# A scan kernel: D times x and the rows' normalisation at other slots of GpSimd's order, the row stores at another slot of SyncE's

**Profiler page.** The page is one execution under the profiler, slowest core; times in us unless marked ns, Lnnn a source line. Parts: engine busy times, 40 slices in busy tenths (PEclk is TensorE's granted clock), DMA queues, the critical chain, the costliest instruction groups (busy, mean ns, idle before and its releaser), DMA issues. The chain is left out here.

```text
span 2782.5 us, 50775 instructions
## 1 busy us (share of the span) xinstructions
PE 2601.6 (93%) x16812; PEld 2385.8 (86%) x16812; DVE 2393.9 (86%) x3391; ACT 2250.7 (81%) x5074; POOL 2135.8 (77%) x2237
## 2 busy tenths in 40 slices
PE   5899999999999999999999999999999976899992
PEld 4899999999999999999999999999999975677762
DVE  2999999999999999999999999999999997221224
ACT  5999999999999999999999999999999962111113
POOL 0788888888888888888888888888888883334314
PEclk9999999999999999999999999999999987999996
DMA  1222222222222222222222222222222222134226
GB/s 61 75 78 77 81 73 80 79 75 80 77 78 82 77 77 77 76 80 76 77 82 75 80 75 80 82 74 79 78 75 79 72 78 92 43 98 104 60 49 253
DMA packets 145746, 225.65 MB, mean 81 GB/s; under 512 B 37836, under 2 KB 84684, under 8 KB 144332
## 3 DMA queue, kind: packets, MB, share of 16 engines
q1 hardware_dynamic: 123044, 188.95, 22.4%
q0 software_dynamic: 9216, 12.59, 2.5%
q10 hardware_dynamic: 13224, 20.86, 2.2%
HBM read 189.27 MB, written 33.05 MB: 80 GB/s over the span
## 5 line engine op out<-in xcount | busy, mean ns | idle before, releaser
L785 POOL TENSOR_TENSOR H<-H,CB 128x640 f32<-128x640 f32 (+1 forms) x832 | 1218.4, 1476 | 199.8 <-DVE H L610 199.7
L610 DVE TENSOR_TENSOR_SCAN H<-DA,PM 128x704 f32<-128x704 f32 (+1 forms) x832 | 1308.8, 1593 | 0.0
L514 ACT ACTIVATE DA<-DT,SM 128x160 f32<-128x160 f32 (+1 forms) x3328 | 1107.1, 422 | 1.6 <-POOL DT L747 0.3
L820 PE MATMUL YB<-H,ID 128*128 128x160 f32 (+1 forms) x6656 | 1044.0, 309 | 0.4 <-POOL H L785 0.4
L820 PEld LDWEIGHTS YB<-H,ID 128*128 128x128 f32 x6656 | 982.2, 191 | 16.5 <-issue 11.2
L579 DVE TENSOR_TENSOR PM<-PM,BB 128x640 f32<-128x640 f32 (+1 forms) x832 | 672.4, 808 | 0.0
L377 ACT ACTIVATE DA<-DA 128x2560 f32<-128x2560 f32 (+1 forms) x206 | 477.9, 2320 | 1.7
L826 PE MATMUL PAZ<-XN,RB 128*128 128x160 f32 x1664 | 254.4, 306 | 0.1
L836 PEld LDWEIGHTS PAZ<-XB,CD 128*128 128x128 f32 x1664 | 237.5, 188 | 16.8
L845 PE MATMUL PAZ<-XC,RB 128*128 128x160 f32 x1664 | 247.8, 302 | 3.3 <-DVE XC L647 3.3
L1285 POOL DMA_INDIRECT YA<-YS,IG x48 | 75.2, 1566 | 221.3 <-ACT YS L1116 209.7
(11 more groups left out here) (157 smaller groups left out, 2790.3 us busy)
## 6 DMA issues: line engine op xcount, KB each, us to landing
BB<-Bd SPq DMA_DIRECT2D x208, 320.0 KB, 3.4
CB<-Cd SPq DMA_DIRECT2D x208, 320.0 KB, 3.2
W<-in_w ACTq DMA_DIRECT2D x16, 1024.0 KB
XT<-in_xT SPq DMA_DIRECT2D x52, 160.0 KB, 2.2
XR<-in_xp SPq DMA_DIRECT2D x208, 40.0 KB
X2d<-VV SPq DMA_DIRECT2D x208, 40.0 KB
YA<-VV SPq DMA_DIRECT2D x208, 40.0 KB
HI<-YA SPq DMA_DIRECT2D x6, 1024.0 KB, 10.0
```

The source lines that it names most:

```text
L514: eng.activation(DA[:, c0 + k0:c0 + k1, :, a, m, 1:11].rearrange("p c b t -> p b c t"), DT[:, j % 2, a].rearrange("p b (c t) -> p b c t", ...
L610: eng.tensor_tensor_scan(H[:, q % 3, u, 0:n], decays(c, g)[:, u], DBX(u)[:, 0:n], 0.0, ALU.mult, ALU.add).then_inc(s_scan, 1)
L785: eng.tensor_tensor(h, h, cb, ALU.mult).then_inc(s_hc, 1)
L820: mm = eng.matmul(yv, ID[:], hv[:, :, :, n, 0:w], start=False, stop=n == 15)
```

**Starting point.**

- median of 3 runs: 2787.14 us (2784.71 to 2788.21)
- the profiled execution's own time: 2784.63 us
- its span in the trace: 2782.5 us
- mean granted TensorE clock: 0.976
- busy over the span: PE 2601.6 (93%), PEld 2385.8 (86%), DVE 2393.9 (86%), ACT 2250.7 (81%), POOL 2135.8 (77%)

**Reference program.**

```python
xc = silu(conv1d(rmsnorm(x) @ W_in_x.T) + conv_b)          # 512 channels
dt = soft_clamp(softplus(xc @ W_dt.T + b_dt), 0.001, 0.1, 0.5)
def step(h, ...):                                          # over 1024 time steps
    h = h * dA_t + dB_t * x_t[:, :, None]
    nrm = sqrt(sum(h * h)); fac = min(20 / (nrm + 1e-8), 1)
    h = where(t % 10 == 0, h * fac, h)
    y = einsum('bdn,bn->bd', h, C_t) + D_param * x_t       # D times x
x1 = x + scale * ((y * silu(gate)) @ W_out.T)
x = layernorm(x + x1)                                      # the rows' normalisation
logits = x @ w_router
x = layernorm(x + experts(x, top2(softmax(logits))))
```

**Modification.** D times x moves from ahead of the product of slot 5 to behind the product of slot 7. The normalisation moves from behind the product of slot 14 to behind that of slot 3 of the next iteration. SyncE issues the eight row stores at slot 6, not at slot 2.

```diff
@@ -323,7 +323,7 @@
                         lg_written(eng, j)
                         eng.wait_ge(s_gt, 2 * NB)
                         eng.dma_start(early.lg, LGd[:, 0:8 * EARLY]).then_inc(s_el, 16)
-                    if s == 2 and ok(i - 2):
+                    if s == 6 and ok(i - 2):
                         j = i - 2
 
                         eng.wait_ge(s_x2, 2 * (j + 1))
@@ -720,16 +720,6 @@
                 for s in range(16):
                     r, u = s // 4, s % 4
                     q = 4 * i + r
-                    if s == 5 and ok(i + 1):
-                        j = i + 1
-                        if j >= 2:
-                            eng.wait_ge(s_ys, 12 * (j - 2) + 10)
-                        eng.wait_ge(s_xc, j + 1)
-                        eng.tensor_tensor(DX[:, j % 2, :, :, 1:21], XC[:, j % 2],
-                                          PV[:, 2, :].unsqueeze(2).unsqueeze(3).to_broadcast([128, 4, 8, 20]),
-                                          ALU.mult).then_inc(s_dx, 1)
-                        if j > 0:
-                            eng.tensor_copy(DX[:, j % 2, :, :, 0:1], DX[:, 1 - j % 2, :, :, 20:21]).then_inc(s_dxh, 1)
                     if s == 8 and ok(i + 2) and ok(i + 3):
                         j = i + 2
                         eng.wait_ge(s_cv, 2 * (j + 1))
@@ -783,9 +773,9 @@
                             eng.wait_ge(s_cb[q % 2], one(q))
                         eng.wait_ge(s_scan, 4 * q + u + 1)
                         eng.tensor_tensor(h, h, cb, ALU.mult).then_inc(s_hc, 1)
-                    if s == 14 and ok(i - 1):
-
-                        j = i - 1
+                    if s == 3 and ok(i - 2):
+
+                        j = i - 2
                         eng.wait_ge(s_mv, 2 * (j + 1))
                         eng.tensor_scalar(NM[:], MVR[:, :, 0], -1.0, 0.0, ALU.mult, ALU.add).then_inc(s_ve, 1)
                         eng.tensor_scalar(SD[:], MVR[:, :, 1], 1.0, 1e-5, ALU.mult, ALU.add).then_inc(s_ve, 1)
@@ -795,6 +785,16 @@
                         for g in range(2):
                             eng.tensor_scalar(VV[:, g], VV[:, g], NM[:, g:g + 1], SD[:, g:g + 1],
                                               ALU.add, ALU.mult).then_inc(s_x2, 1)
+                    if s == 7 and ok(i + 1):
+                        j = i + 1
+                        if j >= 2:
+                            eng.wait_ge(s_ys, 12 * (j - 2) + 10)
+                        eng.wait_ge(s_xc, j + 1)
+                        eng.tensor_tensor(DX[:, j % 2, :, :, 1:21], XC[:, j % 2],
+                                          PV[:, 2, :].unsqueeze(2).unsqueeze(3).to_broadcast([128, 4, 8, 20]),
+                                          ALU.mult).then_inc(s_dx, 1)
+                        if j > 0:
+                            eng.tensor_copy(DX[:, j % 2, :, :, 0:1], DX[:, 1 - j % 2, :, :, 20:21]).then_inc(s_dxh, 1)
 
         def tensor_program(eng):
             def y_sum(q, n0, n1):
```

**Estimate beforehand.** The prediction took VectorE, busy throughout the long stage, to bound the kernel, with 0 us change in steady-state iterations and 0.4 us gained in the drain: 2787.1 - 0.4 = 2786.7 us, range 2783.0 to 2790.5 us.

**After the run.** New time over old: 0.9958, so close to no change.

| | before | after |
|---|---|---|
| median | 2786.76 us (2784.71 to 2788.21, 5 runs) | 2774.96 us (2772.09 to 2776.38, 5 runs) |
| the profiled execution's own time, its span | 2784.63, 2782.5 us | 2774.83, 2772.7 us |
| VectorE busy | 2393.9 us | 2382.4 us |
| `DT` times `XC`, 104 instructions | 63.6 us | 51.8 us |

The ratio is 0.9958, 95% interval [0.9944, 0.9973]: 11.8 us faster by the medians, 7.5 to 15.6 us by the interval. The forecast was 2786.7 us, no change beyond the noise, with a range of 2783.0 to 2790.5.

A forecast was written before the change was run, and what follows sets the result against it.

The forecast's parts named there:

- VectorE sets the pace in the long stage: From 500 to 1500 us, VectorE was taken as the limit: busy 1000.00 of 1000.00 us, GpSimd 883.09.
- The change does not touch VectorE's instructions, so it can only matter if it makes VectorE wait, or in the drain: VectorE's instructions and their number stay the same; steady-state iterations were to change by 0 us.
- GpSimd's work fits the two idle gaps: In GpSimd's quarter two, idle places of 2.58 us take 2.46 us of work; quarter three at most 0.2 us later.
- the carry has 0.86 us of slack: Tightest GpSimd hand-over to VectorE: CAR ends at 1220.79, its copy starts at 1221.65; a 0.2 us lag is absorbed.
- The row stores are safe at the later slot: Row stores start some 8 us later, with most of a quarter left before the next block overwrites the rows.
- About 0.4 us, at most 0.56 us, come back in the drain: In the drain, the last product no longer follows a normalisation, for which TensorE's weight load waited 0.56 us; 0.4 us subtracted.
- The slower end: GpSimd jitter over 1 us delays VectorE 0.3 us in 52 blocks, adding 16 us; slower by over 0.2%: chance 0.08.

**Why the prediction was wrong.**

The main cause of the gain: VectorE's product `DT` times `XC`, which reads both inputs from SBUF, no longer starts while a GpSimd product is reading SBUF. Its 104 instances took 63.6 us before and 51.8 us after, 11.8 us less; the medians differ by 11.8 us, with an interval of 7.5 to 15.6 us. In the old order, with that product left out and a maximum with one input from PSUM in its place, the kernel took 2774.06 us where the kernel before, run beside it, took 2788.84 us. The new order with the same replacement took 2773.31 us, and the period of a block was 42.88 us in both, so the new order gained nothing more that can be measured.

- *VectorE sets the pace in the long stage.* Right: 1000.00 busy us of 1000.00 in both kernels. This is also why every 0.01 us of an instruction that it does once in a block counts in full, 52 times.
- *The change does not touch VectorE's instructions, so it can only matter if it makes VectorE wait, or in the drain.* This step failed. VectorE was already waiting, twice in each block (in slots 6 and 2), inside the duration of `DT` times `XC`. The trace shows no idle time for it, only 0.58 and 0.62 us for an instruction that takes 0.50 and 0.48 us when no GpSimd product is in its way. The prediction took VectorE's durations as fixed, and so had no way in which the blocks could get shorter; they fell from 43.10 to 42.89 us each.
- *GpSimd's work fits the two idle gaps, 2.46 into 2.58 us, and starts quarter three at most 0.2 us later; the carry has 0.86 us of slack.* Right in size, though the normalisation is five instructions and not four. After the change the first product of quarter three starts 0.31 us after its scan ends (0.15 before), `CAR` ends at 1218.75 and its copy starts at 1219.62, 0.87 us. The tighter spot was one that the prediction did not look at: at slot 6 the product of GpSimd ends 0.08 us before `DT` times `XC` starts.
- *The row stores are safe at the later slot.* Right: moved alone they gave 2787.86 us, a ratio of 0.9998 [0.9989, 1.0008].
- *About 0.4 us, at most 0.56 us, come back in the drain.* Nearly: the last two writes of `VV` by VectorE stand 14.11 us apart where they stood 14.74 us apart, 0.6 us less.
- *The slower end: jitter on GpSimd reaches the carry, about 2803 us.* It did not occur, and was not the real danger. With the normalisation and the stores moved and D times x left at its old slot, the product of slot 5 starts 0.16 us ahead of `DT` times `XC`, which takes 1.66 us on average there: 2832.78 us, 43.9 us slower than the kernel before run beside it. The two moves need each other: the normalisation's departure from slot 14 frees slot 2, and D times x must leave slot 5 to make room for it ahead of slot 6.

The shares, from the traces: slot 6 from 0.577 to 0.500 us, 52 times, is 4.0 us, and slot 2 from 0.621 to 0.486 us is 7.0 us; the two late collisions of before, 1.49 and 1.29 us, became 0.49 and 0.97 us; the second is the only one of the 104 instances of the new order that still waits. D times x moved alone gave 4.2 us by the medians; slot 6 fell by the same 4.0 us there, but slot 2 rose to 0.652 us, and its trace shows 2.8 us less in all.

The Trainium skill, "SBUF — State Buffer", section "Who interferes with whom", has the rule: a VectorE instruction with two SBUF inputs contends with a GpSimd instruction that reads SBUF, since its second input comes through the read interface that they share, and one with at most one SBUF input outside the two-port modes does not. The traces agree on both sides: 0.58 against 0.49 us at an overlap of 0.22 to 0.23 us, with two SBUF inputs and with one, and products with one SBUF input that take 811 ns with GpSimd idle and 814 ns with 0.8 us or more of its work left. No run here has a GpSimd instruction at these moments that only writes, so that it is the read which counts is not shown. The same section of the Trainium skill says that the order of issue decides who blocks. The traces agree with this for the most part: where VectorE's instruction starts first, it keeps its 0.50 us, and GpSimd's power of 128x4 takes 1.25 us where it takes 1.03 us elsewhere. But with D times x at its old slot, one `DT` times `XC` of 2.37 us had started ahead of a GpSimd product and still ended 0.36 us behind its end.

**What to carry to other kernels.**

When an engine is busy all the time, compare the durations of one shape with each other, at its different places in the loop: a spread (490 to 1493 ns here) can be a wait that shows as no idle time. Before GpSimd's work is moved, list VectorE's instructions with two SBUF inputs and see what GpSimd runs when they start; end GpSimd's reads before them, or put one input in PSUM. Two moves that help together can hurt when only one is made (11.8 us gained, 43.9 us lost here), so work out where each leaves these starts.

**What the runs showed of the hardware.**

- A wait of `DT` times `XC` for GpSimd's read adds what is left of GpSimd's instruction less about 0.14 us: with 0.23, 0.27, 0.94, 1.13 and 1.31 us left, the instruction of 0.49 us took 0.58, 0.62, 1.29, 1.49 and 1.68 us. With 0.11 us left it took its plain 0.49 us. One instance waited for more than one GpSimd instruction: with 0.40 us of D times x left and a copy and a product close behind, it took 2.37 us.
- A lead of 0.16 us was enough for GpSimd's product of 1.47 us to hold VectorE up by 1.2 us.
- The maximum of one SBUF and one PSUM input took as long (490 ns) as the unhindered product of two SBUF inputs (480 to 500 ns), so without GpSimd in the way the place of the input made no difference here.
